# Decoding of the picked keys by an exclusive or and minima, and two second halves placed behind the next maximum

### What is the reference?

```python
sim = jnp.einsum('pbnhd,pkhd->pbnhk', q, pk_keys)
scores, idx = jax.lax.top_k(sim, PK_TOPK)                   # 16 of 64, on both sides
idx0 = idx[0]
idx1 = idx[1] * NUM_KEYS
index = (idx0[..., :, None] + idx1[..., None, :]).reshape(b, n, HEADS, PK_TOPK * PK_TOPK)
score = (scores[0][..., :, None] + scores[1][..., None, :]).reshape(b, n, HEADS, PK_TOPK * PK_TOPK)
final_scores, pk_idx = jax.lax.top_k(score, FINAL_TOPK)     # positions among the pairs
final_indices = jnp.take_along_axis(index, pk_idx, axis=-1)
...
k = jnp.einsum('bnhk,bnhkd->bnhd', kv_scores, keys_table[ind])
v = jnp.einsum('bnhk,bnhkd->bnhd', kv_scores, values_table[ind])
sim = jnp.einsum('bihd,bjhd->bhij', q, k)
attn = jax.nn.softmax(jnp.where(causal, sim, neg), axis=-1)
out = jnp.einsum('bhij,bjhd->bhid', attn, v)
```

### What does the change do?

In `decode`, a picked pair's position is turned into its two key numbers. Before, a comparison with a ramp made a 16 x 16 one-hot grid for each side, a multiplication put the key number in it, and a sum over each row took it out. Now the 16-bit whole number 64 * position + key of all 16 candidates is combined by exclusive or with 64 * the wanted position, and the minimum of a row, in four halvings, is the key. Further, the second halves of `rank` (with `centre`) and `decode` no longer end a step: they stand in the next step, directly behind `peak`, ahead of `store` and `scale`.

```diff
--- before.py
+++ after.py
@@ -2394,7 +2394,7 @@
     with Scope(nc, "l3m") as u:
         sim, rest = u.sb("sim", [P, 2, QUAD, 2, KEYS]), u.sb("rest", [P, 2, KEYS])
         best, where = u.sb("best", [P, QUAD, 2, TOPK]), u.sb("where", [P, QUAD, 2, TOPK], U32)
-        whereb, partb = u.sb("whereb", [P, 2, QUAD, TOPK], BF16), u.sb("partb", [P, 2, QUAD, TOPK], BF16)
+        whereb, partb = u.sb("whereb", [P, 2, QUAD, TOPK], I16), u.sb("partb", [P, 2, QUAD, TOPK], I16)
         pair, pair2 = u.sb("pair", [P, CELLS]), u.sb("pair2", [P, CELLS])
         hot, code = u.sb("hot", [P, 2 * KEYS * TOPK], BF16), u.sb("code", [P, 2, TOPK], I16)
         final, pos = u.sb("final", [P, 2, QUAD, TOPK]), u.sb("pos", [P, QUAD, TOPK], U32)
@@ -2874,10 +2874,12 @@
 
             def decode(g, slot, half):
                 b, n, c = gather_quad(g)
-                grid = hot[:].rearrange("p (s a k) -> p s a k", s=2 * QUAD, a=TOPK)
+                grid = hot[:].bitcast(I16).rearrange("p (s a k) -> p s a k", s=2 * QUAD, a=TOPK)
                 if half == 0:
                     dve.tensor_scalar(low[:, slot, :], final[:, slot, :, 0], -1.0, None, ALU.mult).then_inc(picked, 1)
-                    dve.tensor_copy(whereb[:].rearrange("p s t k -> p t s k"), where[:])
+                    for s in range(2):
+                        dve.scalar_tensor_tensor(whereb[:, s], bm(iota[:, 0, :], QUAD), float(KEYS), where[:, :, s, :],
+                                                 ALU.mult, ALU.add)
                     dve.tensor_scalar(part[:, 0], pos[:], 4, None, ALU.logical_shift_right)
                     dve.tensor_scalar(part[:, 1], pos[:], 2, None, ALU.logical_shift_right)
                     dve.drain()
@@ -2885,26 +2887,25 @@
                     dve.scalar_tensor_tensor(rowf[:], part[:, 1], float(HIGH - WIDE_CELLS // NARROW), part[:, 0],
                                              ALU.add, ALU.max)
                     dve.drain()
-                    dve.tensor_copy(partb[:, 0], rowf[:])
-                    dve.tensor_scalar(side[:, 0], rowf[:], float(NARROW), float(WIDE_CELLS - HIGH * NARROW), ALU.mult,
-                                      ALU.add)
-                    dve.drain()
-                    dve.scalar_tensor_tensor(side[:, 1], rowf[:], float(TOPK), side[:, 0], ALU.mult, ALU.min)
-                    dve.drain()
-                    dve.tensor_tensor(partb[:, 1], pos[:], side[:, 1], ALU.subtract)
+                    dve.tensor_scalar(partb[:, 0], rowf[:], float(KEYS), None, ALU.mult)
+                    dve.tensor_scalar(side[:, 0], rowf[:], float(KEYS * NARROW),
+                                      float(KEYS * (WIDE_CELLS - HIGH * NARROW)), ALU.mult, ALU.add)
+                    dve.drain()
+                    dve.scalar_tensor_tensor(side[:, 1], rowf[:], float(KEYS * TOPK), side[:, 0], ALU.mult, ALU.min)
+                    dve.drain()
+                    dve.scalar_tensor_tensor(partb[:, 1], pos[:], float(KEYS), side[:, 1], ALU.mult, ALU.subtract)
                     dve.drain()
                     for i in range(QUAD):
                         two = partb[:].rearrange("p s t k -> p (s t) k")[:, 2 * i:2 * i + 2]
-                        dve.tensor_tensor(grid[:, 2 * i:2 * i + 2], iota[:].unsqueeze(1).broadcast_to((P, 2, TOPK, TOPK)),
-                                          two.unsqueeze(3).broadcast_to((P, 2, TOPK, TOPK)), ALU.is_equal)
+                        at = whereb[:].rearrange("p s t k -> p (s t) k")[:, 2 * i:2 * i + 2]
+                        dve.tensor_tensor(grid[:, 2 * i:2 * i + 2], at.unsqueeze(2).broadcast_to((P, 2, TOPK, TOPK)),
+                                          two.unsqueeze(3).broadcast_to((P, 2, TOPK, TOPK)), ALU.bitwise_xor)
                     return
                 dve.drain()
-                for i in range(QUAD):
-                    two = whereb[:].rearrange("p s t k -> p (s t) k")[:, 2 * i:2 * i + 2]
-                    dve.tensor_tensor(grid[:, 2 * i:2 * i + 2], grid[:, 2 * i:2 * i + 2],
-                                      two.unsqueeze(2).broadcast_to((P, 2, TOPK, TOPK)), ALU.mult)
-                dve.drain()
-                dve.tensor_reduce(side[:].rearrange("p s t k -> p (s t) k"), grid, AX, ALU.add)
+                for m in (8, 4, 2):
+                    dve.tensor_tensor(grid[:, :, :, 0:m], grid[:, :, :, 0:m], grid[:, :, :, m:2 * m], ALU.min)
+                    dve.drain()
+                dve.tensor_tensor(side[:].rearrange("p s t k -> p (s t) k"), grid[:, :, :, 0], grid[:, :, :, 1], ALU.min)
                 dve.drain()
                 dve.scalar_tensor_tensor(rowf[:], side[:, 1], float(KEYS), side[:, 0], ALU.mult, ALU.add)
                 dve.drain()
@@ -2977,6 +2978,15 @@
                 when, held = done[0] if done else (None, None)
                 if n is not None:
                     peak(n)
+                p, t = pick_at(s - 1)
+                kind, g = picks[p] if p is not None else (None, None)
+                if kind == "d":
+                    rank(t, 1)
+                    if t == QUAD - 1:
+                        dve.drain()
+                        centre(g, p % 2)
+                elif kind and t == QUAD - 1:
+                    decode(g, p % 2, 1)
                 if when == 0:
                     store(held)
                 before = tile_at(s - 1)
@@ -3016,13 +3026,6 @@
                 unit = unit_summed(s)
                 if unit is not None:
                     sum_up(unit)
-                if kind == "d":
-                    rank(t, 1)
-                    if t == QUAD - 1:
-                        dve.drain()
-                        centre(g, p % 2)
-                elif kind and t == QUAD - 1:
-                    decode(g, p % 2, 1)
 
 
 def constants(nc, ident, ones, upper):
```

### What does the profiler show before the change?

The page is one execution under the profiler, slowest core; times in us unless marked ns, Lnnn a source line. Parts: engine busy times, 40 slices in busy tenths (PEclk is TensorE's granted clock), DMA queues, the critical chain, the costliest instruction groups (busy, mean ns, idle before and its releaser), DMA issues.

```text
span 12645.3 us, 138822 instructions
## 1 busy us (share of the span) xinstructions
PE 9475.4 (75%) x38494; PEld 5042.0 (40%) x38494; DVE 8783.2 (69%) x22927; ACT 6734.3 (53%) x14115; POOL 6963.5 (55%) x5848
## 2 busy tenths in 40 slices
PE   1774666666745656368888888898888888888887
PEld 1561222222223113125444545454545444454545
DVE  3534799789983884676777776777777777767771
ACT  0212444354431002157777777777777777777774
POOL 3000677667850000057777777777777767777771
PEclk9655787777875777579999999999999999999996
DMA  0000233233320000022222222222222222222220
GB/s 20 8 16 3 99 121 121 91 111 117 124 77 11 13 7 9 10 53 64 55 66 56 63 58 64 55 62 60 58 60 58 65 54 66 56 61 57 62 57 21
DMA packets 538605, 723.55 MB, mean 57 GB/s; under 512 B 412866, under 2 KB 420593, under 8 KB 503386
## 3 DMA queue, kind: packets, MB, share of 16 engines
q0 software_dynamic: 168448, 338.54, 10.1%
q1 hardware_dynamic: 369418, 376.55, 9.7%
HBM read 697.87 MB, written 8.42 MB: 56 GB/s over the span
## 4 chain that ended last, share of the span: by engine, by line
PE 30%; DVE 10%; ACT 7%; issue 5%; DVEq 3%; POOL 2%; ACTq 0%; DMA 0%; POOLq 0%
PE l3m_O L2553 6%; PE l3m_acc L2582 6%; PE l3m_S L2536 4%; PE l3m_DX L2572 3%; PE l3m_T L2543 3%; PE l3m_S L2572 2%; POOL l3m_got L2478 2%; ACT l3m_spread L2678 2%; ACT l3m_prob L2707 2%; DVEq L2868 1%; DVE l3m_nmax L2951 1%; PE l3m_DX L2573 1%; PE l3m_T L2503 1%; DVE l3m_hot L2870 1%; ACT l3m_W L2724 1%
## 5 line engine op out<-in xcount | busy, mean ns | idle before, releaser
L2478 POOL DMA_INDIRECT l3m_got<-in_l_table,l3m_row x5120 | 5050.9, 987 | 1983.9 <-issue 1538.5
L2678 ACT ACTIVATE l3m_spread<-l3m_got,l3m_weight 128x128 f32<-128x128 f32 x5120 | 1932.5, 496 | 74.4 <-DMA l3m_got<-in_l_table,l3m_row 40.3
L2582 PE MATMUL l3m_acc<-l3m_W,l3m_values 128*128 128x512 f32 x3072 | 1682.6, 630 | 241.8 <-ACT l3m_W L2724 237.3
L1338 POOL TENSOR_TENSOR m_mul<-m_st,m_wide_c 128x2048 f32<-128x2048 f32 x256 | 1158.7, 4526 | 431.3 <-DVE m_st L1611 425.4
L2960 DVE SCALAR_TENSOR_TENSOR tower_h<-l3m_O,l3m_pinv,tower_h 128x64 f32<-128x64 f32 x512 | 145.3, 284 | 1180.2 <-PE l3m_O L2553 1159.5
L2716 ACT ACTIVATE l3m_probT<-l3m_T 128x512 f32<-128x512 f32 (+3 forms) x1280 | 687.0, 537 | 476.5 <-PE l3m_T L2543 470.4
L1404 PE MATMUL m_W<-m_mul,tower_ident 128*128 128x512 f32 (+1 forms) x1536 | 807.7, 645 | 134.1 <-POOL m_mul L1338 78.7
L2553 PEld LDWEIGHTS l3m_O<-l3m_vo_g,l3m_probT 128*128 128x128 f32 x5440 | 727.7, 197 | 279.3 <-ACT l3m_probT L2716 213.0
L2553 PE MATMUL l3m_O<-l3m_vo_g,l3m_probT 128*128 128x64 f32 x5440 | 754.2, 279 | 77.5 <-ACT l3m_probT L2716 76.6
L2543 PEld LDWEIGHTS l3m_T<-tower_ident,l3m_prob 128*128 128x128 f32 x4352 | 535.2, 149 | 680.1 <-issue 493.3
L2543 PE MATMUL l3m_T<-tower_ident,l3m_prob 128*128 128x128 f32 x4352 | 761.0, 293 | 10.7 <-ACT l3m_vo_g L2699 5.7
(11 more groups left out here) (697 smaller groups left out, 19870.5 us busy)
## 6 DMA issues: line engine op xcount, KB each, us to landing
m_wide_c<-l1a_c SPq DMA_DIRECT2D x256, 1024.0 KB, 4.6
l3m_got<-in_l_table,l3m_row POOLq DMA_INDIRECT x5120
l3m_values<-in_l_table SPq DMA_DIRECT2D x288, 256.0 KB
l0i_img<-in_l_x SPq DMA_DIRECT2D x4, 1024.0 KB, 8.4
l2r_x<-l2a_hT SPq DMA_DIRECT2D x8, 512.0 KB, 5.4
qp_inw<-in_q_inw SPq DMA_DIRECT2D x1, 2336.0 KB, 8.0
l_kept<-l0t_xt,l0t_row POOLq DMA_INDIRECT x128, 2.2
l1a_c<-m_listf SPq DMA_DIRECT2D x16, 128.0 KB, 4.9
```

The costliest lines, as they stand in the source:

```text
L1338: pool.tensor_tensor(mul[:, k % 2], st[:, k % 2], wide_c[:, k % CRING], ALU.mult).then_inc(multiplied, 1)
L2478: pool.indirect_dma_start(got[:, unit % GOT, j, :], None, table, bass.IndirectOffsetOnAxis(ap=row[:, unit // QUAD % RING, unit % QUAD, j:j ...
L2582: pe.matmul(acc[:], values[:, tile, :], W[:], start=(tile == 0), stop=(tile == TILES - 1)).then_inc(blended, 1)
L2678: copy = act.activation(spread[:, unit % 2, :, j], got[:, unit % GOT, j, :], ACT.Copy, scale=weight[:, g % RING, t, j:j + 1])
```

### How long did it take before?

| what | value |
|---|---|
| time, median of 3 runs | 12630.07 us |
| the profiled execution's own time | 12646.99 us |
| its span in the profile | 12645.3 us |
| busy in the span: TensorE, VectorE, ScalarE, GpSimd | 75%, 69%, 53%, 55% |
| busy from 8500 to 9500 us (last stage): the same four | 892, 735, 754, 722 us of 1000 |
| mean granted TensorE clock, 8500 to 9500 us | 0.97 |
| chain that ended last, whole span: PE, DVE, ACT, issue, DVEq | 30%, 10%, 7%, 5%, 3% |

### Faster or slower?

New time over old: 0.9794, so faster.

The changed kernel takes 12366.48 us (median of 8 runs, 12360.76 to 12380.64), against 12630.03 us for the kernel before (8 runs). The ratio is 0.9794, with a 95% interval from 0.9783 to 0.9804: 264 us less. The prediction said 12470 us, with a range from 12350 to 12590.

A forecast was written before the change was run, and what follows sets the result against it. The prediction took deep tiles as bound by the exchange between TensorE and ScalarE, VectorE setting the pace only in part. Gains of 140 and 40 us less 20 us: 12630 - 160 = 12470 us, range 12350 to 12590.

The forecast's parts named there:

- The term for the move: Second halves of `rank` and `decode` leave the path to the next maximum: 560 us shifted, a quarter gained, 140 us.
- The term for the shorter arithmetic: `decode`'s second half: 145 us less VectorE time over 80 quads, a little under a third counted as extra gain, 40 us.
- VectorE's 73% over the whole stage: From 5700 us on, VectorE is 73% busy and sets the pace only in part, idling 1154 us before `scale`.
- The price for a later `scale` and `store`: `scale` and `store` start up to 2 us later, giving back some 20 us.
- The prediction's way to a slower kernel: Later `scale` and `store` hold TensorE 136 us, maxima gain only 90 us: about 12675 us; slower by over 0.2%: chance 0.06.
- The costs of the single instructions: In `decode`: exclusive or stays at 693 ns; three minima of 505 ns and a last of about 0.39 us, 1.9 us.

### Why was the prediction right, and which terms were too small?

The prediction said 12470 us (12350 to 12590), from two gains, 140 us for moving the second halves and 40 us for the shorter arithmetic, less a price of 20 us. The time was 12366 us, 16 us inside the lower end of the range: the direction and the mechanism were right, the gain of 160 us was too small by 104.

**The main cause: VectorE's order within a step.** Before, in steps of level spreading and of decoding, VectorE ended with a second half, 2.1 us long for level spreading (192 steps) and 4.3 us for decoding (80 steps), and the next tile's maximum stood behind it. ScalarE's exponential and then TensorE waited for that maximum. With the second halves put behind the maximum and nothing else changed, the kernel took 12424 us in place of 12632 us, 208 us less, though VectorE had as much to do. ScalarE's idle time in front of the exponential, until the maximum, fell from 284 to 99 us in that kernel, and to 78 us in the whole change. The new arithmetic adds 56 us to that, which makes 264 us.

Part of this gain probably comes through TensorE's clock. Between the first and the last key pick the mean granted clock was 0.958 before, 0.972 with the placement alone and 0.971 after the whole change, so TensorE was less long at the lower of its two levels (1.2 and 2.4 GHz), 580 us before and 389 us after the whole change, and its busy time fell by 93 us with as many matmuls. Nothing but VectorE's order was changed in the placement alone, and all its executions had the higher clock (0.857 to 0.859 over the whole execution, against 0.850 to 0.853), so the clock followed from the order; how much of the 208 us it carries no run separates. It isn't needed for a gain: with the halves behind `scale` and the old arithmetic the clock was 0.956, and the kernel was still 66 us faster than before.

**The place matters, not only that the half is later.** VectorE stands idle in front of `scale` until TensorE has mixed the last tile: 1160 us before, 1056 us after. A half between the maximum and `scale` is in part hidden there. With the halves put behind `scale` instead, the kernel took 12446 us: 80 us of the gain were gone, and VectorE's idle time in front of `scale` was 1123 us. The loss is in the steps of level spreading, 13.3 us from maximum to maximum against 12.7 us. Decode steps didn't lose, 18.9 us against 19.1: for their half it was enough to leave the longest kind of step for the next, shorter one.

**The term for the move.** The prediction shifted 560 us of VectorE's time, with the short decoding, and took a quarter as gain, 140 us. On top of the new arithmetic the move was worth 144 us, of which the halves of level spreading alone brought 102 us and those of decoding alone 27 us. By itself, with the long decoding, it was worth 208 us. The quarter was a guess that no row gives, so that it came out at 144 us is in part luck.

**The term for the shorter arithmetic, 40 us, was too small.** The prediction counted 145 us less work for VectorE and took a little under a third as not yet covered by the move. With the arithmetic alone changed, the kernel took 12510 us, 121 us less, nearly all of the 127 us by which the 80 second halves shrank (4.29 to 2.70 us each). Which term carries the miss depends on the order in which the two are counted. Arithmetic first, it is 121 us against 40 and then 144 against 140 for the move. Move first, as the prediction's words have it, it is 208 us against 140 and then 56 against 40.

Both come from the same step: VectorE's 73% over the whole stage stood for every kind of step, and the gains were fractions, a quarter and a third, of the time moved or saved. But a decode step took 23.5 us from one maximum to the next, against 10.8 us for other gathered steps. VectorE does idle in it, 4.7 us on the mean in front of `scale`. From `scale` to the next maximum, though, it takes 16.9 us, about 1.3 us of them waiting for another engine, and ScalarE waited for that maximum at the end of 58 of 77 such steps, also at deep tiles (all 33 with 9 blocks or more), where the prediction took TensorE and ScalarE as the bound. What comes off between `scale` and the maximum of such a step comes off the time. Behind the maximum the same shortening is worth 56 us, probably since part of the half is hidden in front of `scale` already.

**The price for a later `scale` and `store`, 20 us, wasn't there.** TensorE waited 0.7 us in all for `scale` after the change. With the old, longer decoding in the same place it waited 25.2 us: the shorter half is what fits into the gap. The prediction's way to a slower kernel, TensorE held 0.5 us in each of 272 steps, did not happen.

**The costs of the single instructions were right.** The exclusive or took 693 ns like the comparison that it replaced, and the four halvings 1.91 us against 1.9 us predicted. Both the comparison and the exclusive or have an operand that stays on the same element along the innermost dimension; the multiplication of the same size, whose operands both advance, took 420 ns. By the Trainium skill, "VectorE: DVE Perf Modes", in its sections "What auto-detection actually checks" and "The perf-mode tier table", an operation of two tensors makes two results in a cycle if all are of 16 bits and advance by one element, and one otherwise, and a sum over a row makes one in bf16 and in fp32. This case's traces agree: 693 against 420 ns for 512 elements, and 2286 ns for the sum over 2048 bf16 elements, where the first halving makes 1024 results from the same grid in 697 ns.

**What was given back.** From one maximum to the next, decode steps shrank by 4.4 us each, 339 us in 77 steps, and rank steps by 95 us in all. The other gathered steps grew from 10.8 to 11.7 us, 206 us together: the moved half now runs there, and a step that had been short while others caught up isn't any longer. Of the remaining 78 us of waits for the maximum, 69 us are in steps of level spreading; what keeps them wasn't tried.

### What carries over to other kernels?

In an engine that takes its work in order, put the instruction that another engine waits for in front of all that can come later, and put the rest where the engine stands idle anyway: here moving the same 272 pieces of work, with the old decoding, was worth 208 us in front of a known wait and 66 us behind it. A piece that comes once in several steps may also go from the longest step to a shorter one, as decoding did. Weigh a shortening by the step it is in, not by the engine's mean share: look at the distance from one releasing instruction to the next, by kind of step. A key can be taken out of a grid of 16-bit whole numbers as a minimum, in halvings of two contiguous halves: 1.9 us here, in place of 4.0 us for a multiplication and a sum over each row.

### What did the runs show of the hardware?

The later halvings hardly get cheaper. 1024 results took 697 ns and 512 took 427 ns, but 256 results, in runs of 2 elements, took 396 ns, and the last 128, single elements 16 apart with a 32-bit output, took 391 ns. `rank`'s minima show the same in this trace (693, 430 and 395 ns). From 512 to 256 results the time falls by 31 ns where the step before fell by 270 ns. So the last two halvings make 384 of the 1920 results and take 787 of the 1911 ns. Whether the short runs make them slow, or something else, was not tested.
